# Folds with the value weights stationary, turned back by transposes; queries in pairs; the first piece copied by ScalarE

## The chip, the cores and the metric

The kernel runs on one core of one Trainium2 chip. The metric is the device time of one execution in microseconds (us). TensorE multiplies matrices and transposes, VectorE and ScalarE work elementwise and copy results out of PSUM, SyncE issues the transfers; the engines run side by side and wait for one another by semaphores.

## The reference

Eight graphs of 2048 nodes with 64 features pass four layers. Each layer is a residual attention over the edges of `adj`, followed by a layer norm:

```python
x = _layernorm(x + _L0_gnn_ref(x, adj, ...))  # "node" layer: one head, scores src[i] + dst[j]
x = _layernorm(x + _L1_gnn_ref(x, adj, ...))  # "line" layer: softmax along columns
x = _layernorm(x + _L2_gnn_ref(x, adj, ...))  # "attention" layer: four heads, q.k scores
x = _layernorm(x + _L3_gnn_ref(x, adj, ...))  # "cosine" layer: softmax along columns

# the attention layer
v = einsum('bnd,hdo->bhno', x, Wv) + bv;  q = ... Wq, bq;  k = ... Wk, bk
scores = leaky_relu(einsum('bhno,bhmo->bhnm', q, k) / sqrt(64), 0.2)
prop = softmax(scores + mask, axis=-1)
out = leaky_relu(mean(einsum('bhnm,bhmo->bhno', prop, v), axis=1), 0.2)
```

The kernel multiplies the attention weights with the nodes themselves (64 features) and applies `Wv` (or `W` of the node layer) to the result. This last step is called the fold.

## The kernel before

The eight graphs are done in four pairs; a pair runs through the four layers, the two graphs of a layer one after the other. A stage is one graph in one layer. The change lies in the class `Rows` and the functions `rows_tensor`, `rows_scalar` and `rows_vector`, which do the node layer (32 tiles per pair of graphs) and the attention layer (128 tiles: two graphs, four heads, 16 tiles). The column layers (line and cosine) are other functions.

A tile n is 128 rows of one head's 128 x 2048 attention matrix. In the attention layer it passes these steps, each engine doing its list in the order in which the code is written:

- scores: TensorE makes the scores of tile n+2 while it works on tile n (`scores(n + 2)`, L698): four matmuls of 512 columns from 64 rows, two on the lower and two on the upper 64 rows of its array, into four banks of PSUM.
- ScalarE takes them in two halves of 1024 columns through the leaky function (`leaky`, L809); VectorE adds the mask and finds the extreme, again in two halves (`add_mask`, L898); ScalarE takes the exponential with the row sums (`exp`, L818). In the node layer there are no scores matmuls, and leaky (L799) and mask (L888) are one instruction each.
- transposes: TensorE turns the tile in sixteen 128x128 transposes (`transposes`, L722), in four pieces of four; each piece goes into a bank of its own. The pieces are copied to `turned` by VectorE (`evacuate`, L909) and ScalarE (L829). In the attention layer ScalarE copies the second piece and VectorE the other three; in the node layer they take two each.
- product: for each pair of tiles sixteen matmuls (`product`, L736), the nodes' 64 features stationary, 256 columns of `turned` moving, eight of them in each of two later tiles. ScalarE copies the product to `folded_in` (`copy_product`, L838).
- fold: after eight tiles (a group g) eight matmuls (`fold`, L748), each with 128 columns of `folded_in` stationary and the 64 columns of the value weights moving. It stands in tile 8g+10, between that tile's transposes and its product; VectorE then divides by the row sums and adds to `mixed` (`mix`, L923, L928, L931) at the end of the same tile.
- query: at every odd tile of the first three heads one matmul of 256 columns (`next_query`, L710) makes the queries of two tiles of the next head, and ScalarE copies them with the bias (`copy_query`, L848).

Pieces, folds, queries and the preparations of the next stage share three banks of PSUM in a ring. `table` writes down the order of their use; the fourth user from any one gets the same bank and waits for the copy that empties it (`await_bank`). So within one tile the fourth piece of transposes waits for the copy of the first.

Beside the tiles run `side_tensor`, `side_scalar` and `side_vector`: the preparation of the next stage (among others the transposes L308) and the finish of the stage before (a chain of small steps f = 0, 1, ... on VectorE and ScalarE). `finish_at(k)` says from which tile, or half tile in the node layer, that chain is done in stage k.

Of the kernel before, what the change touches and what calls it, by code (L numbers as in the profile page):

```python
# [13 lines left out]
P = 128  # L14
BANK = 512
# [12 lines left out]
def build(nc, x, adj, w0, w0_t, a0, gamma, beta, w1, w1_t, b1, a1, ba1, a2, ba2,  # L28
# [10 lines left out]
    with ctx:  # L39
# [177 lines left out]
        def finish_at(k):  # L217

            return (0, 6, 0, 5, 1, 4, 0, 5)[k % PAIR]
# [68 lines left out]

        held = tmp_b[:, :, :].rearrange("p t d -> p (t d)")
# [302 lines left out]
        r_folded = sem("r_folded")  # L592
        r_sums = sem("r_sums")
# [3 lines left out]
        u_out = sem("u_out")  # L597

        class Rows:

            def __init__(self, q, heads):
# [10 lines left out]
                self.by_act = (1,) if heads else (1, 3)  # L612
                self.by_dve = (0, 2, 3) if heads else (0, 2)
                before = q * (2 * T * (2 + HEADS)) + (4 * T if heads else 0)
                self.act0 = before
                self.dve0 = 4 * self.n0 - before
# [9 lines left out]
            def evacuated(self, n, c):  # L626

                act = c in self.by_act
                mine = [k for k in range(4) if (k in self.by_act) == act]
# [3 lines left out]
            def query_count(self, p):  # L633

                s, pl = p * 2 // self.stage, p % (self.stage // 2)
                return self.u0 + s * ((HEADS - 1) * 8) + pl + 1

            def has_query(self, p):
                return self.heads and p % (self.stage // 2) < T * (HEADS - 1) // 2

            def table(self):
# [3 lines left out]
                for n in range(self.steps):  # L645
# [7 lines left out]
                    if n % 2 == 1 and self.has_query(n // 2):  # L653
                        order.append((("query", n // 2), (u_out, self.query_count(n // 2))))
                    for c in range(4):
# [23 lines left out]
        def rows_tensor(pe, r):  # L679
            heads, n0, p0 = r.heads, r.n0, r.p0  # L680

            def scores(n):
# [4 lines left out]
                if t % 2 == 0 and head > 0:  # L687
                    pe.wait_ge(u_out, r.query_count(s * (r.stage // 2) + (head - 1) * 8 + t // 2))
# [13 lines left out]
            def next_query(p):  # L702

                if not r.has_query(p):
                    return
                s, pl = p * 2 // r.stage, p % (r.stage // 2)
                head, q = pl // 8 + 1, pl % 8
                at = r.await_bank(pe, ("query", p))
# [625 lines left out]
```

## Time and profile before

| | us |
|---|---|
| median of three runs | 5871.78 (5869.8 to 5875.55) |
| the profiled execution | 5874.21 |
| its span, first to last instruction | 5872.4 |
| TensorE matmuls busy | 5247.7 (89%) |
| VectorE busy | 4520.0 (77%) |
| ScalarE busy | 4566.8 (78%) |

The profile covers one execution. A row of a timeline merges equal instructions that follow each other: when the first started (us from the start of the span), how long the group lasted, the engine, the line of the kernel, operation, output and inputs, shapes, the count, and in brackets the engine's idle time before it and what ended it. A matmul in float32 leaves two records. The ends of matmuls are modelled and a group's end overlaps the next one's start; the distance from start to start is what the group cost.

### The profile page before, as it was taken

How to read it: one execution, taken by the hardware profiler on the slowest of the kernel's cores; microseconds unless marked ns; L12 is line 12 of the kernel's file. 1: busy time of each engine (PE TensorE's matmuls, PEld its weight loads, DVE VectorE, ACT ScalarE, POOL GpSimd, SP SyncE). 2: the span in 40 equal slices, each digit the busy share in tenths (PEclk: the TensorE clock that was granted, in tenths of full speed). 3: DMA queues.
4: the chain of work that ended last, by engine and by line, in shares of the span. 5: the costliest groups of instructions: out<-in, count | busy, mean ns of one | idle time of the engine just before them, and what ended most of it. 6: DMA issues, size and time to landing. Idle time of an engine off the chain costs nothing. (4 is left out here: it accounts for less than half of the span.)

```text
span 5872.4 us, 91036 instructions
## 1 busy us (share of the span) xinstructions
PE 5247.7 (89%) x36652; PEld 3136.3 (53%) x36652; DVE 4520.0 (77%) x7116; ACT 4566.8 (78%) x4831; POOL 24.1 (0%) x16
## 2 busy tenths in 40 slices
PE   6789999987778999998777899999887789999987
PEld 5446666543544666654354466665435446666542
DVE  6877777778877777777888777777788877777778
ACT  6777777778878777777887878777788787777777
POOL 0000000000000000000000000000000000000000
PEclk9999999999989999999998999999999899999999
DMA  4200000000410000000041000000005100000000
GB/s 156 87 1 1 1 1 1 1 1 22 155 69 1 1 1 1 1 1 1 22 166 57 1 1 1 1 1 1 1 22 180 44 1 1 1 1 1 1 1 8
DMA packets 55395, 149.23 MB, mean 25 GB/s; under 512 B 38208, under 2 KB 38592, under 8 KB 38592
## 3 DMA queue, kind: packets, MB, share of 16 engines
q1 hardware_dynamic: 54976, 143.41, 7.1%
q8 instruction: 292, 4.78, 0.3%
q14 instruction: 127, 1.04, 0.1%
HBM read 139.20 MB, written 4.19 MB: 24 GB/s over the span
## 5 line engine op out<-in xcount | busy, mean ns | idle before, releaser
L909 DVE COPY turned<-ps 128x512 f32<-128x512 f32 x1792 | 1186.5, 688 | 780.6 <-PE ps L722 778.0
L722 PE MATMUL ps<-ident,probs 128*128 128x128 f32 x10240 | 1373.3, 283 | 197.7 <-ACT probs L818 97.4
L722 PEld LDWEIGHTS ps<-ident,probs 128*128 128x128 f32 x10240 | 1116.4, 142 | 747.2 <-issue 400.1
L809 ACT ACTIVATE probs<-ps,head_bias 128x1024 f32<-128x1024 f32 x1024 | 1088.7, 1113 | 487.6 <-PE ps L698 487.5
L818 ACT ACTIVATE probs<-probs,lowest 128x2048 f32<-128x2048 f32 x640 | 1287.9, 2012 | 0.6 <-DVE lowest L888 0.6
L736 PE MATMUL ps<-turned,nodes 128*64 128x256 f32 x10240 | 1263.5, 390 | 2.2 <-ACT turned L829 2.2
L698 PE MATMUL ps<-feat_t,query 64*128 64x512 f32 x4096 | 1122.5, 616 | 4.0 <-DVE lowest L1182 2.6
L736 PEld LDWEIGHTS ps<-turned,nodes 128*64 128x64 f32 x10240 | 688.8, 138 | 391.7 <-issue 79.7
L898 DVE CUSTOM_DVE_ANT_0 probs<-probs,mask,lowest 128x1024 f32<-128x1024 f32 x512 | 657.7, 1284 | 76.0 <-DVE lowest L898 2.5
L698 PEld LDWEIGHTS ps<-feat_t,query 64*128 64x128 f32 x4096 | 435.8, 187 | 382.1 <-issue 358.3
L898 DVE CUSTOM_DVE_ANT_0 probs<-probs,mask 128x1024 f32<-128x1024 f32 x512 | 622.5, 1216 | 5.3 <-ACT probs L809 5.3
L1040 PE MATMUL ps<-turned,v_norm 128*64 128x512 f32 x2048 | 555.4, 668 | 65.7 <-DVE v_norm L1153 58.0
L1013 PE MATMUL ps<-ident_b,mask 128*128 128x128 fp8e5 x4096 | 330.7, 231 | 252.8 <-DVE turned L1166 191.9
L1114 ACT ACTIVATE turned<-turned,lowest 128x2048 f32<-128x2048 f32 x256 | 509.9, 1992 | 49.3 <-DVE lowest L1182 49.2
L829 ACT ACTIVATE turned<-ps 128x512 f32<-128x512 f32 x768 | 451.5, 599 | 101.3 <-PE ps L722 101.1
L1013 PEld LDWEIGHTS ps<-ident_b,mask 128*128 128x128 fp8e5 x4096 | 251.3, 103 | 485.0 <-DVE turned L1166 323.1
L1166 DVE SCALAR_TENSOR_TENSOR turned<-ps,less_beta,probs 128x1024 f32<-128x1024 f32 x256 | 316.8, 1279 | 105.0 <-PE ps L1024 98.0
L1182 DVE CUSTOM_DVE_ANT_0 turned<-ps,turned,lowest 128x1024 f32<-128x1024 f32 x256 | 328.7, 1284 | 38.2 <-DVE lowest L1182 1.5
L1182 DVE CUSTOM_DVE_ANT_0 turned<-ps,turned 128x1024 f32<-128x1024 f32 x256 | 311.5, 1217 | 7.5 <-PE ps L1013 6.5
L888 DVE CUSTOM_DVE_ANT_0 probs<-probs,mask 128x2048 f32<-128x2048 f32 x128 | 292.6, 2286 | 7.5 <-ACT probs L799 6.6
L1090 ACT ACTIVATE turned<-query,row_bias 128x2048 f32<-128x2048 f32 x128 | 255.2, 1994 | 52.9 <-PE ps L1040 42.5
L1040 PEld LDWEIGHTS ps<-turned,v_norm 128*64 128x64 f32 x2048 | 135.7, 148 | 279.0 <-issue 188.7
(131 smaller groups left out, 3913.9 us busy)
## 6 DMA issues: line engine op xcount, KB each, us to landing
adj_in<-in_adj SPq DMA_DIRECT2D x128, 1024.0 KB, 4.8
nodes<-in_x SPq DMA_DIRECT2D x8, 512.0 KB, 4.0
out<-tmp_a SPq DMA_DIRECT2D x8, 512.0 KB, 3.9
wv_sb<-in_wv SPq DMA_DIRECT2D x2, 64.0 KB, 2.1
probs<-in_wq_t SPq DMA_DIRECT2D x2, 64.0 KB, 2.3
probs<-in_wk_t SPq DMA_DIRECT2D x2, 64.0 KB, 2.5
probs<-in_bv SPq DMA_DIRECT2D x1, 128.0 KB, 3.1
w_sb<-in_w SPq DMA_DIRECT2D x2, 32.0 KB, 2.0
```

Of the source, the lines that this page charges most:

```text
L698: mm = pe.matmul(ps[:, S0 + col:S0 + col + BANK], query[rows, head % 2, t * P:(t + 1) * P], feat_t[rows, s, col:col + BANK], start=True, s ...
L722: mm = pe.transpose(ps[:, at + u * P:at + (u + 1) * P], probs[:, r.slot(n), j * P:(j + 1) * P], ident[:])
L736: mm = pe.matmul(ps[half:half + D, O0:O0 + 2 * P], nodes[:, s, j, :], turned[:, p % 2, j, :], start=(j < 2), stop=(j >= T - 2))
L809: act.activation(probs[:, r.slot(n), cols], ps[:, S0 + hf * HALF:S0 + (hf + 1) * HALF], ACT.Prelu, bias=head_bias[:, s, t, head:head + 1], ...
L818: act.activation(probs[:, r.slot(n), :], probs[:, r.slot(n), :], ACT.Exp, bias=lowest[:, n % SLOTS, 1:2], scale=-1.0, accum_out=denom[:, t ...
L829: act.activation(turned[:, p % 2, 4 * c:4 * c + 4, (n % 2) * P:(n % 2 + 1) * P], ps[:, at:at + BANK].rearrange("p (a b) -> p a b", a=4), A ...
L898: dve.tensor_tensor_reduce(row, row, mask[:, s, t, hf * HALF:(hf + 1) * HALF], GROW, first, ALU.add, ALU.min, lowest[:, n % SLOTS, hf:hf + ...
L909: dve.tensor_copy(turned[:, p % 2, 4 * c:4 * c + 4, (n % 2) * P:(n % 2 + 1) * P], ps[:, at:at + BANK].rearrange("p (a b) -> p a b", a=4)). ...
L1013: mm = pe.matmul(ps[:, at + u * P:at + (u + 1) * P], mask_f[:, s, hf * 8 + u, t * P:(t + 1) * P], ident_b[:], start=(u % 4 == 0), stop=(u ...
L1040: mm = pe.matmul(ps[up * D:(up + 1) * D, C0 + bank * BANK:C0 + (bank + 1) * BANK], v_norm[:, n % GROUP, :], probs_t[:, n % GROUP, q * BANK ...
L1114: act.activation(probs_t[:, n % GROUP, :], probs_t[:, n % GROUP, :], ACT.Exp, bias=lowest[:, n % 2, 1:2], scale=-1.0, accum_out=denom[:, n ...
L1182: dve.tensor_tensor_reduce(dst, ps[:, at:at + HALF], dst, GROW, first, ALU.add, ALU.min, lowest[:, n % 2, hf:hf + 1]).then_inc(c_used, 1)
```

## The change

- The fold is two matmuls, each with the 64 columns of the value weights stationary and 512 columns of `folded_in` moving; the results lie in the lower and the upper 64 rows of one bank. It stands at the end of tile 8g+10, behind the product.
- ScalarE copies that bank to `fold_rows`, which is the memory of `part` (`copy_fold`, first thing in tile 8g+11).
- Four transposes turn it back into a second bank (`turn_back`), in tile 8g+11 behind that tile's transposes; VectorE's `mix` reads that bank, at the end of tile 8g+11. At the end of a layer, copy, transposes and mix follow the last fold directly.
- The finish of the first graph's node stage starts half a tile later (`finish_at`, 6 to 7).
- The queries of four tiles are made together, at every fourth tile: two matmuls, one on the lower and one on the upper 64 rows, into two banks of the ring; ScalarE's two copies follow each other.
- In the attention layer ScalarE copies the first piece and VectorE the other three; ScalarE's copy now stands between the two halves of `leaky`.

```diff
-            return (0, 6, 0, 5, 1, 4, 0, 5)[k % PAIR]
+            return (0, 7, 0, 5, 1, 4, 0, 5)[k % PAIR]
...
+        fold_rows = part[:, :, :].rearrange("p t d -> p (t d)")
...
+        CHUNKS = {False: ((0, 4), (4, 4), (8, 4), (12, 4)), True: ((0, 4), (4, 4), (8, 4), (12, 4))}
+        BY_ACT = {False: (1, 3), True: (0,)}
+        BY_DVE = {False: (0, 2), True: (1, 2, 3)}
...
-                self.by_act = (1,) if heads else (1, 3)
-                self.by_dve = (0, 2, 3) if heads else (0, 2)
...
+            def quad_of(self, n):
+
+                if not self.heads or n % GROUP != 1 or n % self.stage >= T * (HEADS - 1):
+                    return None
+                return n // GROUP
...
                     if n >= FOLD and n % FOLD == 2:
-                        order.append((("fold", n // FOLD - 1), (r_mixed, self.g0 + n // FOLD)))
-                order.append((("fold", self.steps // FOLD - 1), (r_mixed, self.g0 + self.steps // FOLD)))
+                        order.append((("fold", n // FOLD - 1), (r_fold_out, self.g0 + n // FOLD)))
+                    if n >= FOLD and n % FOLD == 3:
+                        order.append((("back", n // FOLD - 1), (r_mixed, self.g0 + n // FOLD)))
...
-            def next_query(p):
+            def next_query(n):
...
-                at = r.await_bank(pe, ("query", p))
-                cols = slice(q * 2 * P, (q + 1) * 2 * P)
-                pe.matmul(ps[:, at:at + 2 * P], mix_sb[0:D, head, :], feat_t[0:D, s, cols],
-                          start=True, stop=True).then_inc(u_made, 1)
+                ats = [r.await_bank(pe, ("query", m, up)) for up in range(2)]
+                for up in range(2):
+                    rows = slice(up * D, (up + 1) * D)
+                    cols = slice((t + 2 * up) * P, (t + 2 * up + 2) * P)
+                    pe.matmul(ps[:, ats[up]:ats[up] + 2 * P], mix_sb[rows, head + 1, :], feat_t[rows, s, cols],
+                              start=True, stop=True).then_inc(u_made, 1)
...
-                back = wv_sb[:, head * D:(head + 1) * D] if heads else w0_sb[:, 0:D]
-                for k in range(FOLD):
-                    mm = pe.matmul(ps[:, at + k * D:at + (k + 1) * D], folded_in[:, k * P:(k + 1) * P], back,
-                                   start=True, stop=True)
+                weights = wv_sb[:, head * D:(head + 1) * D] if heads else w0_sb[:, 0:D]
+                for hf in range(2):
+                    mm = pe.matmul(ps[hf * D:(hf + 1) * D, at:at + BANK], weights,
+                                   folded_in[:, hf * BANK:(hf + 1) * BANK], start=True, stop=True)
                 mm.then_inc(r_folded, 1)
+
+            def turn_back(g):
+
+                pe.wait_ge(r_fold_out, r.g0 + g + 1)
+                at = r.await_bank(pe, ("back", g))
+                dst = ps[:, at:at + BANK].rearrange("p (h u d) -> p u h d", h=2, u=GROUP)
+                for u in range(GROUP):
+                    mm = pe.transpose(dst[:, u], fold_rows[:, u * P:(u + 1) * P], ident[:])
+                mm.then_inc(r_fold_turned, 1)
...
+            def copy_fold(g):
+
+                at = r.at["fold", g]
+                act.wait_ge(r_folded, r.g0 + g + 1)
+                if r.g0 + g > 0:
+                    act.wait_ge(r_added, r.g0 + g)
+                act.activation(fold_rows, ps[:, at:at + BANK], ACT.Copy).then_inc(r_fold_out, 1)
...
-                leaky(n + 2)
-                for c in r.by_act:
-                    evacuate(n, c)
+                if heads:
+                    leaky(n + 2, (0,))
+                    for c in r.by_act:
+                        evacuate(n, c)
+                    leaky(n + 2, (1,))
...
-                dve.wait_ge(r_folded, r.g0 + g + 1)
+                dve.wait_ge(r_fold_turned, r.g0 + g + 1)
...
-                if n >= FOLD and n % FOLD == 2:
+                if n >= FOLD and n % FOLD == 3:
                     mix(n // FOLD - 1)
```

TensorE in tiles 8g+10 and 8g+11 of the attention layer, before: scores, transposes, fold, product, then query, scores, transposes, product.

```order
L698 MATMUL ps<-feat_t,query 128x512 x4
L722 MATMUL ps<-ident,probs 128x128 x16
L748 MATMUL ps<-wv_sb,folded_in 128x64 x8
L736 MATMUL ps<-turned,nodes 64x256 x8
L710 MATMUL ps<-feat_t,mix_sb 128x256
L698 MATMUL ps<-feat_t,query 128x512 x4
L722 MATMUL ps<-ident,probs 128x128 x16
L736 MATMUL ps<-turned,nodes 64x256 x8
```

The same two tiles after the change (line numbers of the changed kernel; L775 is the fold, L785 the transposes that turn it back, `part` the memory of `fold_rows`).

```order
L723 MATMUL ps<-feat_t,query 128x512 x4
L749 MATMUL ps<-ident,probs 128x128 x16
L763 MATMUL ps<-turned,nodes 64x256 x8
L775 MATMUL ps<-folded_in,wv_sb 64x512 x2
L723 MATMUL ps<-feat_t,query 128x512 x4
L749 MATMUL ps<-ident,probs 128x128 x16
L785 MATMUL ps<-ident,part 128x2x64 x4
L763 MATMUL ps<-turned,nodes 64x256 x8
```

The fold has moved behind the product and is two matmuls; four transposes stand in the next tile; the query has left that tile and stands, doubled, two tiles on.

ScalarE in the same two tiles, before: product copy, both halves of leaky, the second piece, the exponential; then query copy and the same again.

```order
L838 ACTIVATE folded_in<-ps 128x256
L809 ACTIVATE probs<-ps,head_bias 128x1024 x2
L829 ACTIVATE turned<-ps 128x4x128
L818 ACTIVATE probs,denom<-probs,lowest 128x2048
L848 ACTIVATE query<-ps,query_bias 128x256
L809 ACTIVATE probs<-ps,head_bias 128x1024 x2
```

After (L877 product copy, L847 leaky, L868 piece, L856 exponential, L886 the new copy of the fold):

```order
L877 ACTIVATE folded_in<-ps 128x256
L847 ACTIVATE probs<-ps,head_bias 128x1024
L868 ACTIVATE turned<-ps 128x4x128
L847 ACTIVATE probs<-ps,head_bias 128x1024
L856 ACTIVATE probs,denom<-probs,lowest 128x2048
L886 ACTIVATE part<-ps 128x512
L847 ACTIVATE probs<-ps,head_bias 128x1024
```

The piece has moved between the halves of leaky, and the fold's copy stands ahead of tile 8g+11's work.

## Rows read from the trace of the kernel before

**Rows 1.** The page: busy time of the engines; granted TensorE clock in 40 slices.
```profile
PE 5247.7 (89%) x36652; PEld 3136.3 (53%) x36652; DVE 4520.0 (77%) x7116; ACT 4566.8 (78%) x4831; POOL 24.1 (0%) x16
...
PEclk9999999999989999999998999999999899999999
```

**Rows 2.** Busy time by stretch: the last node layer, the last attention layer.
```profile
4413.00:4618.00 205.00, 158.21 (x1228) 113.14 (x1230) 182.93 (x226) 166.27 (x190) 0.00 (x0) 0.93 0.44 155
...
4800.00:5614.00 814.00, 804.39 (x5538) 498.00 (x5539) 609.57 (x978) 630.08 (x751) 2.90 (x1) 0.99 0.00 1
```

**Rows 3.** Timeline of TensorE, attention layer: start, duration, engine, line, shapes, count.
```profile
5007.43 1.99 PE L698 MATMUL ps<-feat_t,query 64*128 64x512 f32 x8
5009.34 2.10 PE L722 MATMUL ps<-ident,probs 128*128 128x128 f32 x16
5011.37 1.95 PE L736 MATMUL ps<-turned,nodes 128*64 128x256 f32 x16
5013.25 0.48 PE L710 MATMUL ps<-feat_t,mix_sb 64*128 64x256 f32 x1
5013.26 0.69 PE L698 MATMUL ps<-feat_t,query 64*128 64x512 f32 x1
...
5015.59 2.10 PE L722 MATMUL ps<-ident,probs 128*128 128x128 f32 x16
...
5021.41 2.10 PE L722 MATMUL ps<-ident,probs 128*128 128x128 f32 x16
5023.48 1.97 PE L748 MATMUL ps<-wv_sb,folded_in 128*128 128x64 f32 x16
5025.38 1.95 PE L736 MATMUL ps<-turned,nodes 128*64 128x256 f32 x16
```

**Rows 4.** Timeline of TensorE, cosine layer: four matmuls with 64 columns stationary.
```profile
5800.61 1.94 PE L1040 MATMUL ps<-turned,v_norm 128*64 128x512 f32 x8
5802.47 1.99 PE L1024 MATMUL ps<-feat_t 64*128 64x512 f32 x8
```

**Rows 5.** Timeline of TensorE: eight transposes of a line stage's finish, then scores.
```profile
4821.86 1.09 PE L431 MATMUL ps<-ident,tmp_b 128*128 128x128 f32 x8
4822.89 1.99 PE L698 MATMUL ps<-feat_t,query 64*128 64x512 f32 x8
```

**Rows 6.** Timeline of ScalarE and VectorE in the tiles of rows 3.
```profile
5008.66 2.13 ACT L809 ACTIVATE probs<-ps,head_bias 128x1024 f32<-128x1024 f32 x2 [0.74 <-PE ps L698]
...
5010.04 0.69 DVE L909 COPY turned<-ps 128x512 f32<-128x512 f32 x1 [1.08 <-PE ps L722]
...
5011.15 2.01 ACT L818 ACTIVATE probs<-probs,lowest 128x2048 f32<-128x2048 f32 x1
...
5013.04 0.21 ACT L818 ACTIVATION_READ_ACCUMULATOR probs<-probs,lowest 128x1 f32 x1
...
5013.98 0.47 ACT L848 ACTIVATE query<-ps,query_bias 128x256 f32<-128x256 f32 x1 [0.73 <-PE ps L710]
...
5014.92 2.12 ACT L809 ACTIVATE probs<-ps,head_bias 128x1024 f32<-128x1024 f32 x2 [0.46 <-PE ps L698]
```

**Rows 7.** Waits of TensorE, last attention layer: us in total, times, longest.
```profile
PE ps L722 <- DVE turned L909: 4.3, 6, 1.1
```

**Rows 8.** Timeline at an attention layer's end: the last fold and the mix.
```profile
5631.35 2.00 PE L748 MATMUL ps<-wv_sb,folded_in 128*128 128x64 f32 x16 [0.48 <-ACT folded_in L838]
...
5633.39 0.69 DVE L928 SCALAR_TENSOR_TENSOR part<-ps,inv 128x512 f32<-128x512 f32 x1 [5.80 <-PE ps L748]
...
5634.12 0.69 DVE L931 TENSOR_TENSOR mixed<-part,mixed 128x512 f32<-128x512 f32 x1
```

**Rows 9.** Timeline of ScalarE in a node layer: a plain tile; where a finish starts.
```profile
1595.68 1.09 ACT L829 ACTIVATE turned<-ps 128x512 f32<-128x512 f32 x2
...
1620.86 1.06 ACT L517 ACTIVATE tmp_b<-mixed 128x1024 f32<-128x1024 f32 x1 [2.19 <-DVE mixed L931]
```

**Rows 10.** The page's costliest groups: ScalarE's copies of pieces (mean 599 ns).
```profile
L829 ACT ACTIVATE turned<-ps 128x512 f32<-128x512 f32 x768 | 451.5, 599 | 101.3 <-PE ps L722 101.1
```

More of the change, by code:

```diff
@@ L628, in evacuated, with turned, query_count @@
                 act = c in self.by_act
-                mine = [k for k in range(4) if (k in self.by_act) == act]
+                mine = self.by_act if act else self.by_dve
                 at = (self.act0 if act else self.dve0) + n * len(mine) + mine.index(c) + 1
                 return (r_evac_act if act else r_evac_dve), at
[L633 to L639, printed above, removed]
+            def turned(self, n, chunks):
+                return self.turned0 + n * len(self.chunks) + chunks
+            def query_count(self, m, up):
+                s, ml = m * GROUP // self.stage, m % (self.stage // GROUP)
+                return self.u0 + s * ((HEADS - 1) * 8) + 2 * ml + up + 1
+            def quad_of(self, n):
+                if not self.heads or n % GROUP != 1 or n % self.stage >= T * (HEADS - 1):
+                    return None
+                return n // GROUP
             def table(self):
@@ L778, in tile @@
                     product(n // 2 - 1, range(0, 8) if n % 2 == 0 else range(8, 16))
+                if n >= FOLD and n % FOLD == 2:
+                    fold(n // FOLD - 1)
                 r.side(side_tensor, pe, n, 1)
@@ L801, in leaky @@
                     return
-                if t == 0 and head == 0:
+                if t == 0 and head == 0 and 0 in halves:
                     act.wait_ge(*out_by_unit[r.k0 + s, 4])
-                for hf in range(2):
+                for hf in halves:
                     if n >= SLOTS:
-                        act.wait_ge(r_turned, (n0 + n - SLOTS) * 4 + 2 + 2 * hf)
+                        act.wait_ge(r_turned, r.turned(n - SLOTS, len(r.chunks) if hf else r.half_chunks))
                     cols = slice(hf * HALF, (hf + 1) * HALF)
@@ L839, in copy_product, with copy_query @@
                                ACT.Copy).then_inc(r_prod_out, 1)
[L841 to L849 removed]
+            def copy_fold(g):
[4 more added lines that the diff above has]
+                act.activation(fold_rows, ps[:, at:at + BANK], ACT.Copy).then_inc(r_fold_out, 1)
+            def copy_query(n):
+                m = r.quad_of(n)
+                if m is None:
+                    return
+                s, head, t = r.place(m * GROUP)
+                for up in range(2):
+                    at = r.at["query", m, up]
+                    cols = slice((t + 2 * up) * P, (t + 2 * up + 2) * P)
+                    act.wait_ge(u_made, r.query_count(m, up))
+                    act.activation(query[:, (head + 1) % 2, cols], ps[:, at:at + 2 * P],
+                                   ACT.Identity, bias=query_bias[:, head + 1:head + 2]).then_inc(u_out, 1)
             def run(lead_next):
@@ L908, in evacuate @@
                     dve.wait_ge(r_product, p0 + p - 1)
-                dve.tensor_copy(turned[:, p % 2, 4 * c:4 * c + 4, (n % 2) * P:(n % 2 + 1) * P],
-                                ps[:, at:at + BANK].rearrange("p (a b) -> p a b", a=4)).then_inc(r_evac_dve, 1)
+                dve.tensor_copy(turned[:, p % 2, j0:j0 + size, (n % 2) * P:(n % 2 + 1) * P],
+                                ps[:, at:at + size * P].rearrange("p (a b) -> p a b", a=size)).then_inc(r_evac_dve, 1)
             def mix(g):
-                at = r.at[("fold", g)]
+                at = r.at["back", g]
                 s, head, t = r.place(g * FOLD)
@@ L947, in tile @@
                 r.side(side_vector, dve, n, 0)
-                for c in range(4):
-                    if c not in r.by_act:
-                        evacuate(n, c)
+                for c in r.by_dve:
+                    evacuate(n, c)
                 if not heads and n + 3 < r.steps:
```

80 lines of the change are left out of this document (46 added, 34 removed).

## The prediction

> **What bounds the kernel now.** I read the page first: TensorE is busy for 89% of the span, VectorE for 77%, ScalarE for 78%, and TensorE's granted clock is at or near its higher level, 2.4 GHz, nearly throughout [rows 1]. Such averages hide the stages, so the table by stretches came next. In the attention layer over four heads TensorE is busy for 804.39 of 814.00 us, VectorE for 609.57 and ScalarE for 630.08; in the node layer VectorE leads with 182.93 of 205.00 us [rows 2]. The four attention layers are alike and hold 4 x 814 = 3256 us, so what TensorE issues there is time, and what the other two do there is cover.
>
> The timeline of TensorE confirms it [rows 3]. I take the distance from one start to the next, because ends are modelled. A plain tile is scores 5007.43 to 5009.34 (1.91 us), transposes to 5011.37 (2.03), half a product to 5013.25 (1.88): 5.82 us with no wait. A tile with a query matmul takes 5013.25 to 5015.59 = 2.34 us up to its transposes, 0.43 more than a plain one. A tile with a fold has transposes of 2.07 and a fold from 5023.48 to 5025.38 = 1.90, so the fold costs 1.94 us. The costs simply add, which is what a bound engine looks like.
>
> **The change, part by part.**
>
> Query pairs. Now one matmul of 256 columns on the lower 64 rows stands at every odd tile of three heads: 8 x 3 x 2 batches = 48 per attention layer. A record of the scores, whose second matmul uses the upper 64 rows, starts 0.01 us after the query's first record [rows 3]: the two row halves run side by side, and the 0.43 us is what the lower half carries alone. The change puts two queries, one on each half, at every fourth tile. Both halves then carry 0.43 us, once for four tiles instead of twice: 24 pairs in the place of 48 single ones, so 24 x 0.43 = 10.3 us per layer go. From above: if the pair ran one after the other, nothing would be saved; I take the full value because the scores themselves are such pairs, four matmuls of 512 columns in 1.91 us.
>
> Folds. Removed: eight matmuls with sixteen weight loads of 128 columns, 1.94 us per eight tiles. Added: two matmuls of 512 columns with the value weights stationary, in the two column halves. The column layers have four of this form (128x64 weights, 512 columns) from 5800.61 to 5802.47 = 1.86 us, so two take 0.93 [rows 4]. Added too: four transposes. Eight with the same strided target take 4821.86 to 4822.89 = 1.03, so four take 0.52; sixteen plain ones take 2.03, so four take 0.51 [rows 3, 5]. The new matmuls stand behind a product of the same weight shape and the new transposes behind transposes, so I add nothing for a change of shape. Net 1.94 - 0.93 - 0.51 = 0.50 us, for fifteen of sixteen groups per layer (the last is below): 7.5 us.
>
> By the row a transpose costs 0.13 us. The Trainium skill, TensorE: Matmul & The Clock Gate, section Part 4: PE-mode transpose, gives about 275 ns for a 128x128 transpose inside a kernel; four would then be 1.10 us, the fold would save nothing (-0.09 us), and the total below would be 4 x 15 x 0.59 = 35 us worse, 5833. It speaks against the change, but here the trace disagrees by a factor of two and decides.
>
> What ScalarE gains in work. The new copy of a fold is a 128x512 copy out of PSUM, 599 ns [rows 10], at the head of tile 8g+11. Queued behind it are that tile's scores halves, the piece of transposes and the exponential. ScalarE ends its exponential just as the next tile's scores start (5013.04 + 0.21 = 5013.25), and starts on those scores only 1.23 us after the tile's start (5008.66 against 5007.43) [rows 3, 6]. The tile before holds the new fold, so it is 0.93 us longer and ScalarE is free early; the fold's copy fits into that 1.23 us. The cover is this wait for scores; without it 0.6 us x 60 folds = 36 us would show. Two query copies in one tile instead of one in each of two: the first starts 0.73 us after the query (5013.98 against 5013.25) and takes 0.47, and the scores of such a tile are taken up at 1.67 us (5014.92), so a second one fits between. I cost them at nothing; uncovered, 24 x 0.47 = 11 us per layer.
>
> First piece by ScalarE, between its two score halves. VectorE now starts the first piece 0.70 us after the transposes start (5010.04 against 5009.34) [rows 6]. ScalarE's first half runs from 1.23 to 2.3 us of the tile, the piece is ready at 1.91 + 0.70 = 2.61, so ScalarE idles 0.3 us, copies to 3.2, does the second half, and starts its exponential at about 4.2 instead of 3.72 (5011.15). It ends near 6.3, 2.1 later; the next transposes need it at 5.82 + 1.91 = 7.73. So 1.4 us of cover is left. The ring of three banks makes the fourth piece of transposes wait for the first one's copy: wanted at 1.91 + 1.52 = 3.43, free at 3.2 plus a short delay. That is the tightest place, with 0.1 to 0.2 us to spare. VectorE starts later (second piece) but has its own 1 us per tile.
>
> A gain beside it: where VectorE is late from a layer's normalization, the fourth piece now waits for it, 4.3 us per attention layer [rows 7]. With the first piece on ScalarE, VectorE's pieces are wanted only in the next tile, about 4 us later. Bounds 0 and 4.3; I take 3.0, since the delays are of 1 us each.
>
> Ends of layers. The last fold is followed by nothing that hides it: from its start to the mix 5631.35 to 5633.39 = 2.04 us [rows 8]. After: 0.93, a copy of 0.60, transposes 0.51, and about 0.2 for each of three hand-overs (VectorE's 0.70 after the first transposes, less their own 0.51), 2.6. That is 0.6 us for each of two layers per pair of batches: 1.2 us.
>
> Node layers. ScalarE there is back to back in plain tiles [rows 9], so each of three copies may show at 0.5 to 0.6 us. Against it, the normalization stretch is VectorE's, where ScalarE waits 2.19 us for the mixed rows anyway [rows 9], and the shorter fold frees TensorE. The mix comes a tile later, and the finish with it. Bounds -0.5 and +3.5 us per layer (three copies and one mix of 2 x 0.69 us [rows 8] uncovered); I take +1.0, near the cover.
>
> Sum per pair of batches: -10.3 - 7.5 - 3.0 + 1.2 + 1.0 = -18.6 us; four pairs: -74 us. The profiled execution took 5874.21 us for a span of 5872.4, the median is 5871.78; the span's 5872.4 - 74 and the median's 5871.8 - 74 give the same 5798 us.
>
> **The rivals.**
>
> A, the pair of queries doesn't overlap (or a bank of the ring holds it up): the 10.3 us goes, 4 x 8.3 = 33 us are left: 5839. For it: both matmuls wait for two of three banks. Against: those banks' copies end over 1 us before. If the fold's gain fails instead, 4 x 7.5 = 30 us go: 5828.
>
> B, slower: ScalarE becomes the bound of the attention tiles. Its place is the first piece, for which it now stops between the halves, and on which the fourth piece of transposes waits. It decides as soon as the copy starts 0.2 us later than I have it; the loss is then paid in each of 512 tiles. At 0.3 us a tile it is 154 us, against the gain of 74: 5952. The break-even is 74 / 512 = 0.14 us a tile. For it: 0.1 to 0.2 us of spare time. Against: ScalarE's work is 630 / 128 = 4.9 us a tile, and the wait of 0.3 makes 5.2 of 5.82 us.
>
> C, no difference: the new hand-overs on TensorE (two banks for a query, a bank for the turned fold, the copy) each stall it by about what was saved: 5865 or so. Each is named above with its cover, so it takes several at once.
>
> **How the numbers follow.** Forecast, with its own bounds of 5786 (all of the 4.3 us, node layers at -0.5) to 5815: 65%. A or the fold's part of it, 5815 to 5840: 20%. C: 5%. B: 6%, and 4% for a gain beyond 5786. The range is 5780 to 5840. A measurement here can tell about 0.2%, 12 us. Faster 0.89, same 0.05, slower 0.06.
>
> **What would show it.** Right: plain tiles still 5.82 us; pair tiles 6.25, one in four; the two fold matmuls followed 0.93 us later by scores, the four transposes followed 0.51 us later by the product; no wait of TensorE on ScalarE's copies; waits on VectorE's copies gone near the start of each batch. Wrong: plain tiles longer than 5.82 us with the fourth piece waiting for ScalarE (B); a pair tile of 6.7 us (A); node layers longer by over 3.5 us each.

## The result, and the profile after

The changed kernel takes 5766.35 us (median of four executions, 5761.6 to 5769.29) beside 5870.79 us for the kernel before on the same chip (5865.95 to 5875.55): a ratio of 0.9821 [0.9804, 0.9838]. It is faster by 104 us; the forecast was 74, and the time lies 14 us below the predicted range. The profiled execution took 5769.29 us with a span of 5767.5.

The page of the changed kernel first: the span, busy time by engine, ScalarE's copies of pieces among the costliest groups.

```profile
span 5767.5 us, 90091 instructions
...
PE 5129.1 (89%) x36012; PEld 3012.5 (52%) x36012; DVE 4472.7 (78%) x7116; ACT 4636.9 (80%) x4911; POOL 24.1 (0%) x16
...
L868 ACT ACTIVATE turned<-ps 128x512 f32<-128x512 f32 x768 | 451.7, 601 | 232.1 <-PE ps L749 232.0
```

Against [rows 1] TensorE has lost 119 us of busy time and 640 records and is still busy for 89%: it was the bound and it still is. ScalarE has gained 70 us of work. It still makes 768 copies of pieces of 0.60 us, but in front of them it now idles 232 us where it idled 101 [rows 10]: that is the stop between the two score halves.

Busy time by stretch, cut from the first to the last exponential of the last node layer and of the last attention layer; columns as in [rows 2].

```profile
4330.10:4541.00 210.90, 164.78 (x1198) 115.06 (x1200) 183.03 (x226) 166.84 (x192) 0.00 (x0) 0.88 0.43 150
4725.10:5507.40 782.30, 774.06 (x5418) 471.06 (x5416) 597.23 (x977) 644.79 (x767) 2.90 (x1) 1.00 0.00 1
```

Cut at the same two exponentials, the kernel before has 203.8 and 813.6 us. So the attention layer is 31.3 us shorter and the node layer 7.1 us longer, at a lower granted clock of TensorE (0.88 where before has 0.93); in a second profile of the changed kernel (run 9) that layer is only 1.3 us longer, so a single layer's figure says little. Over the whole span, after minus before by stretch:

| stretch (four of each) | forecast | measured |
|---|---|---|
| attention layers | -83 (4 x -20.8) | -125.4 (-31.2 to -31.4 each) |
| node layers | +4 | +16.1 (+2.1, +2.3, +4.7, +7.0) |
| ends, line and cosine layers | +5 | +4.4 |
| sum | -74 | -105 |

Two terms are mis-sized, with opposite signs; every other profile of a kernel with the new fold in the node layers shows the second one too (listed at run 7). The timeline of TensorE in the attention layer shows the first: a plain tile, a tile with a pair of queries, a fold, and the turn back one tile later (start, duration, line, count; compare [rows 3]).

```profile
4925.06 1.99 PE L723 MATMUL ps<-feat_t,query 64*128 64x512 f32 x8
4926.98 2.00 PE L749 MATMUL ps<-ident,probs 128*128 128x128 f32 x16
4928.91 1.95 PE L763 MATMUL ps<-turned,nodes 128*64 128x256 f32 x16
4930.78 0.70 PE L737 MATMUL ps<-feat_t,mix_sb 64*128 64x256 f32 x4
4931.32 1.88 PE L723 MATMUL ps<-feat_t,query 64*128 64x512 f32 x8
4933.14 2.00 PE L749 MATMUL ps<-ident,probs 128*128 128x128 f32 x16
...
4940.79 1.95 PE L763 MATMUL ps<-turned,nodes 128*64 128x256 f32 x16
4942.57 1.03 PE L775 MATMUL ps<-folded_in,wv_sb 128*64 128x512 f32 x4
4943.53 1.99 PE L723 MATMUL ps<-feat_t,query 64*128 64x512 f32 x8
4945.45 2.00 PE L749 MATMUL ps<-ident,probs 128*128 128x128 f32 x16
4947.41 0.63 PE L785 MATMUL ps<-ident,part 128*128 128x128 f32 x4
4947.97 1.95 PE L763 MATMUL ps<-turned,nodes 128*64 128x256 f32 x16
```

Scores (4925.06 to 4926.98) and product (4928.91 to 4930.78) take 1.92 and 1.87 us, as before. The sixteen transposes between them take 1.93 us, where [rows 3] have 2.03. No matmul of theirs was touched by the change. A plain tile is now 5.73 us (the median of the layer, and here 4925.06 to 4930.78 = 5.72), and the forecast had it stay at 5.82. That tenth of a microsecond occurs 512 times.

The same tile on ScalarE and VectorE (in brackets: idle time before, and what ended it):

```profile
4926.30 1.11 ACT L847 ACTIVATE probs<-ps,head_bias 128x1024 f32<-128x1024 f32 x1 [0.49 <-PE ps L723]
4927.67 0.60 ACT L868 ACTIVATE turned<-ps 128x512 f32<-128x512 f32 x1 [0.26 <-PE ps L749]
4928.16 1.11 ACT L847 ACTIVATE probs<-ps,head_bias 128x1024 f32<-128x1024 f32 x1
4929.16 2.01 ACT L856 ACTIVATE probs<-probs,lowest 128x2048 f32<-128x2048 f32 x1
...
4928.11 1.89 DVE L967 COPY turned<-ps 128x512 f32<-128x512 f32 x3 [1.26 <-PE ps L749]
```

ScalarE starts the first piece 0.69 us after the transposes start (4927.67 against 4926.98) and is through 0.60 us later, at +1.29. VectorE used to start it at +0.70 and, at 0.69 us a copy, was through at +1.39 [rows 6]. The difference of the two ends is the tenth that TensorE has won.

That the transposes of before waited for that copy can be seen only by cutting a window through them. Three windows open 1.46 us after a plain tile's first transpose: before, after, and half_copy (below). The first row of each is the last five transposes, from the twelfth on; the second is the product.

```profile
5010.60 0.84 PE L722 MATMUL ps<-ident,probs 128*128 128x128 f32 x5
5011.37 0.44 PE L736 MATMUL ps<-turned,nodes 128*64 128x256 f32 x2
```

```profile
4928.23 0.74 PE L749 MATMUL ps<-ident,probs 128*128 128x128 f32 x5
4928.91 0.44 PE L763 MATMUL ps<-turned,nodes 128*64 128x256 f32 x2
```

```profile
5139.63 0.71 PE L777 MATMUL ps<-ident,probs 128*128 128x128 f32 x5
5140.27 0.44 PE L791 MATMUL ps<-turned,nodes 128*64 128x256 f32 x2
```

The twelfth transpose starts 1.26, 1.25 and 1.26 us after the first (5010.60 - 5009.34; 4928.23 - 4926.98; 5139.63 - 5138.37): no difference so far. From it to the product takes 0.77 us before, 0.68 after, 0.64 with half a copy. All that differs lies at the start of the fourth piece, which uses the first piece's bank again. By single starts (medians of the last attention layer) the two distances from the twelfth transpose to the fourteenth are 0.184 and 0.164 us before, against 0.109 within a piece; after, they are 0.109 and 0.144; with half a copy both are 0.109.

TensorE's waits in the last attention layer of the changed kernel (us in total, times, longest):

```profile
PE ps L334 <- DVE adj_in L375: 4.1, 1, 4.1
PE ps L749 <- ACT probs L856: 1.7, 3, 0.9
PE ps L737 <- DVE turned L967: 1.3, 2, 0.9
PE ps L749 <- ACT turned L868: 1.2, 2, 0.9
```

The transposes' wait for VectorE's copies, 4.3 us [rows 7], is gone from that line. The queries wait 1.3 us for them now, and 1.2 us of waits on ScalarE's copies are new.

The second term: the node layer. The first fence is TensorE in the last node layer of the changed kernel; the second is the granted clock of the stretch 4509.00 to 4514.30 (the value in front of the last two).

```profile
4505.35 1.08 PE L775 MATMUL ps<-folded_in,w_sb 128*64 128x512 f32 x4
4509.01 5.38 PE L309 MATMUL ps<-ident,nodes 128*64 128x128 f32 x64 [2.58 <-DVE nodes L404]
4514.32 2.12 PE L749 MATMUL ps<-ident,probs 128*128 128x128 f32 x16
```

```profile
4509.00:4514.30 5.30, 5.29 (x64) 5.14 (x64) 0.69 (x1) 1.61 (x4) 0.00 (x0) 0.68 0.01 3
```

The same place in the kernel before: timeline, and the stretch of those transposes.

```profile
4590.88 3.80 PE L308 MATMUL ps<-ident,nodes 128*64 128x128 f32 x64
4594.61 2.12 PE L722 MATMUL ps<-ident,probs 128*128 128x128 f32 x16
```

```profile
4590.88:4594.60 3.72, 3.72 (x66) 3.38 (x62) 2.06 (x3) 1.44 (x3) 0.00 (x0) 1.00 0.43 176
```

The 64 records are 32 transposes, made as matmuls with the identity (two records each): the line layer's preparation, which reads the rows that the node layer's finish writes. Before, they start without a wait and take 3.73 us at the higher clock. After, the finish comes later (half a tile, by `finish_at`), TensorE waits 2.58 us for its last operation (L404), and then issues the transposes in 5.31 us at a granted clock of 0.68, a mean between the two levels (1.2 and 2.4 GHz). The wait and the slower transposes come to 4.2 us in this layer, which is 7.0 us longer. The wait stands in all four node layers, 9.2 us in all:

```profile
PE ps L309 <- DVE nodes L404: 9.2, 4, 2.6
```

The slow transposes stand in two of the four.

### The profile page after: what moved, and what is told of

Read it like the earlier page. It is cut to its first block and busy times, and to the rows that moved or that the text cites. A ratio compares the mean times of both kernels' runs of the same rounds, so it can differ in the third digit from the quotient of the medians.

```text
span 5767.5 us, 90091 instructions
## 1 busy us (share of the span) xinstructions
PE 5129.1 (89%) x36012; PEld 3012.5 (52%) x36012; DVE 4472.7 (78%) x7116; ACT 4636.9 (80%) x4911; POOL 24.1 (0%) x16
## 5 line engine op out<-in xcount | busy, mean ns | idle before, releaser
L967 DVE COPY turned<-ps 128x512 f32<-128x512 f32 x1792 | 1139.3, 685 | 718.3 <-PE ps L749 715.9
L749 PE MATMUL ps<-ident,probs 128*128 128x128 f32 x10240 | 1328.0, 282 | 192.1 <-ACT probs L856 94.8
L847 ACT ACTIVATE probs<-ps,head_bias 128x1024 f32<-128x1024 f32 x1024 | 1138.0, 1112 | 357.8 <-PE ps L723 347.8
L856 ACT ACTIVATE probs<-probs,lowest 128x2048 f32<-128x2048 f32 x640 | 1283.8, 2006 | 0.7 <-DVE lowest L945 0.6
L723 PE MATMUL ps<-feat_t,query 64*128 64x512 f32 x4096 | 1032.3, 615 | 4.0 <-DVE lowest L1239 2.6
L868 ACT ACTIVATE turned<-ps 128x512 f32<-128x512 f32 x768 | 451.7, 601 | 232.1 <-PE ps L749 232.0
L723 PEld LDWEIGHTS ps<-feat_t,query 64*128 64x128 f32 x4096 | 374.8, 188 | 441.4 <-issue 420.3
```

The lines of the kernel that those rows point to most:

```text
L723: mm = pe.matmul(ps[:, S0 + col:S0 + col + BANK], query[rows, head % 2, t * P:(t + 1) * P], feat_t[rows, s, col:col + BANK], start=True, s ...
L749: mm = pe.transpose(ps[:, at + u * P:at + (u + 1) * P], probs[:, r.slot(n), j * P:(j + 1) * P], ident[:])
L847: act.activation(probs[:, r.slot(n), cols], ps[:, S0 + hf * HALF:S0 + (hf + 1) * HALF], ACT.Prelu, bias=head_bias[:, s, t, head:head + 1], ...
L856: act.activation(probs[:, r.slot(n), :], probs[:, r.slot(n), :], ACT.Exp, bias=lowest[:, n % SLOTS, 1:2], scale=-1.0, accum_out=denom[:, t ...
L868: act.activation(turned[:, p % 2, j0:j0 + size, (n % 2) * P:(n % 2 + 1) * P], ps[:, at:at + size * P].rearrange("p (a b) -> p a b", a=size ...
L967: dve.tensor_copy(turned[:, p % 2, j0:j0 + size, (n % 2) * P:(n % 2 + 1) * P], ps[:, at:at + size * P].rearrange("p (a b) -> p a b", a=siz ...
```

## The experiments

Two questions: is the unforeseen 0.1 us a tile the first piece's copy (theory 1) or something else that the change brought (rival)? And is the node layers' 16 us the later finish, or the fold's copies? Runs 1 to 4, 5 to 8 and 9 to 12 were each made on one chip, beside the kernel before (medians 5873.85, 5875.1 and 5874.02 us). Stretches are compared as in the table above, each from one profiled execution. The runs' kernels hold these versions behind switches; the diffs here are shortened and written without the switches.

**Run 1: the first piece back on VectorE.** The changed kernel with one part undone:

```diff
-        BY_ACT = {False: (1, 3), True: (0,)}
-        BY_DVE = {False: (0, 2), True: (1, 2, 3)}
+        BY_ACT = {False: (1, 3), True: (1,)}
+        BY_DVE = {False: (0, 2), True: (0, 2, 3)}
...
-                if heads:
-                    leaky(n + 2, (0,))
-                    ...
+                leaky(n + 2)
+                for c in r.by_act:
+                    evacuate(n, c)
```

> The changed kernel with one part undone: VectorE copies the first piece again and ScalarE the second, behind both halves of leaky. Theory 1 (in the kernel before, the fourth piece of transposes waits in every attention tile, by 0.09 us, for VectorE's copy of the first piece, which takes 0.69 us where ScalarE's takes 0.60; the stall is too short for the profile to show as idle time): sixteen transposes go from 1.93 back to 2.03 us, a plain tile from 5.73 to 5.82 us, and with the late copies at the start of a batch an attention layer is 15 us longer: 5766 + 4 x 15 = 5826 us. Rival (the piece matters only where VectorE is late, as the prediction had it, and the 0.09 us per tile comes from the queries or the fold): plain tiles stay at 5.73 us, 5766 + 4 x 4 = 5782 us.

Measured: 5821.31 us (5813.89 to 5826.4), ratio 0.9912 [0.9898, 0.9927]. Transposes take 2.03 us again, a plain tile 5.82 (scores, transposes, product):

```profile
5132.56 1.99 PE L745 MATMUL ps<-feat_t,query 64*128 64x512 f32 x8
5134.48 2.10 PE L777 MATMUL ps<-ident,probs 128*128 128x128 f32 x16
5136.51 1.95 PE L791 MATMUL ps<-turned,nodes 128*64 128x256 f32 x16
```

The attention layers are 61.2 us shorter than before, where the changed kernel's are 125.4: half of the gain hangs on who copies one piece of four, and when.

**Run 2: that part alone.** The same lines, the other way round, in the kernel before.

> The kernel before with one part alone: ScalarE copies the first piece, between the halves of leaky; folds and queries as before. Theory 1: plain attention tiles 5.73 us, transposes 1.93, and 5871 - 4 x 15 = 5810 us. Rival (only the late copies are gained): plain tiles 5.82, 5871 - 4 x 4 = 5855 us.

Measured: 5820.73 us (5811.13 to 5828.02), 0.9911 [0.9897, 0.9926]. The transposes take 1.93 us, a plain tile 5.73, without any other part of the change:

```profile
5131.22 1.99 PE L745 MATMUL ps<-feat_t,query 64*128 64x512 f32 x8
5133.14 2.00 PE L777 MATMUL ps<-ident,probs 128*128 128x128 f32 x16
5135.07 1.95 PE L791 MATMUL ps<-turned,nodes 128*64 128x256 f32 x16
5136.95 1.99 PE L745 MATMUL ps<-feat_t,query 64*128 64x512 f32 x8
```

The attention layers lose 14.2 us each. 128 tiles x 0.095 us are 12.2 of these; the other 2 are what there is for the late copies of [rows 7], of which the forecast hoped for 3.0. The time is 11 us above the 5810 that theory 1 gave and 34 below the rival's 5855.

**Run 3: the query pairs alone.** In the kernel before:

```diff
-                if n % 2 == 1:
-                    next_query(n // 2)
+                next_query(n)
...
+                for up in range(2):
+                    pe.matmul(ps[:, ats[up]:ats[up] + 2 * P], mix_sb[rows, head + 1, :], feat_t[rows, s, cols],
```

> The kernel before with the queries in pairs alone. Both theories of the piece say that 24 x 0.43 us go from each attention layer and plain tiles stay at 5.82 us: 5871 - 41 = 5830 us. If the pair doesn't overlap: no change, 5871. If the 0.09 us per plain tile came from the queries: 5871 - 41 - 46 = 5784 us.

Measured: 5832.53 us (5829.41 to 5836.72), 0.9933 [0.9918, 0.9948]. The attention layers lose 41.0 us, 10.3 each; a plain tile stays at 5.82. The term of the forecast was 10.3.

**Run 4: the new fold alone.** In the kernel before:

```diff
+                if n >= FOLD and n % FOLD == 3:
+                    turn_back(n // FOLD - 1)
...
-                if n >= FOLD and n % FOLD == 2:
-                    fold(n // FOLD - 1)
...
+                if n >= FOLD and n % FOLD == 2:
+                    fold(n // FOLD - 1)
```

with `copy_fold`, the mix at `n % FOLD == 3` and `finish_at` of 7.

> The kernel before with the new fold alone, in both layers that have it. As the prediction had it: -7.5 us per attention layer, and +2.2 us per pair of batches for ends and node layers: 5871 - 21 = 5850 us. As the trace after the change suggests (fold 0.96 and four transposes 0.56 us, so -5.6 us per attention layer, and node layers and ends longer by about 5 us per pair): 5871 - 2 = 5869 us.

Measured: 5850.15 us (5845.81 to 5853.21), 0.9961 [0.9947, 0.9975]. The attention layers lose 21.8 us (5.5 each, forecast 7.5), the node layers gain 12.3: already here, with neither of the other parts, they grow. The stretches from an attention layer's end through the cosine layer to the next node layer are 10.9 us shorter in this profile; nothing in the change explains that, and it stays open (the same stretches are 5.9 us longer in run 2's profile and 7.7 shorter in run 5's, with kernels that leave them alone). That the sum of the forecast's terms (5850) came out is luck: two of its terms are off, one in each direction, and the rest is this stretch.

In the attention layers the three parts alone make -56.6 - 41.0 - 21.8 = -119.4 us, all together -125.4: they add up to within 6 us.

**Run 5: half of VectorE's first copy.** In the kernel before, the copy that theory 1 takes for the bound is made shorter, on the same engine (two of its four blocks aren't copied):

```diff
             def evacuate(n, c):
                 ...
+                if heads and c == 0:
+                    size = 2
```

> The kernel before, with VectorE's copy of the first piece in the attention layer reduced to two of its four blocks (the other two blocks of the product's input are left as they were); nothing else is moved. Theory 1 (the fourth piece of transposes waits in each tile for that copy): the copy is about 0.27 us shorter, the wait of 0.13 us between the twelfth and the thirteenth transpose goes, sixteen transposes take about 1.90 us, a plain tile 5.69: 5872 - 512 x 0.13 = 5805 us, and some us more from late copies. Rival (ScalarE's place or its lower load on PSUM makes the transposes faster, not the time at which the bank is free): plain tiles stay at 5.82 us, 5872 - 10 = 5862 us.

Measured: 5804.81 us (5804.49 to 5808.39), 0.9883 [0.9868, 0.9898]. The transposes take 1.90 us, a plain tile 5.69; the third of the three windows above shows where. VectorE's row for that copy:

```profile
5139.06 0.42 DVE L1009 COPY turned<-ps 128x256 f32<-128x256 f32 x1 [0.95 <-PE ps L777]
```

0.42 us where there were 0.69, and TensorE's pace follows. The attention layers lose 57.1 us, 9 less than 512 x 0.13 = 66; where the rest went was not followed up. That the time meets the 5805 expected is partly luck, since 12 us of this profile's gain lie in stretches that the edit doesn't touch. The tile's 0.13 us isn't: with runs 1 and 2 it settles the matter, the bank of the first piece was a wait in every attention tile of the kernel before. Of its 0.13 us the change takes away 0.10; some 0.035 are left (1.93 against 1.90), and taking those too wasn't tried.

**Run 6: ScalarE's first piece behind both score halves.** The changed kernel, with the copy where the forecast's rival B would put it:

```diff
-                    leaky(n + 2, (0,))
-                    for c in r.by_act:
-                        evacuate(n, c)
-                    leaky(n + 2, (1,))
+                    leaky(n + 2)
+                    for c in r.by_act:
+                        evacuate(n, c)
```

> The changed kernel with ScalarE's copy of the first piece moved behind both halves of leaky, where the second piece's copy was before; VectorE still copies the other three. Theory 1: the copy starts about 0.66 us later in every tile, the fourth piece of transposes waits that much longer, plain tiles grow from 5.73 to about 6.4 us: 5766 + 512 x 0.66 = 6104 us (rival B of the prediction, brought about on purpose). Rival (the bank isn't what the fourth piece waits for): plain tiles stay at 5.73, 5766 us.

Measured: 6070.13 us (6056.04 to 6072.54), 1.0329 [1.0313, 1.0344]. TensorE and ScalarE in one tile:

```profile
5131.84 1.53 PE L777 MATMUL ps<-ident,probs 128*128 128x128 f32 x12
5133.82 0.66 PE L777 MATMUL ps<-ident,probs 128*128 128x128 f32 x4 [0.45 <-ACT turned L907]
5134.40 1.95 PE L791 MATMUL ps<-turned,nodes 128*64 128x256 f32 x16
...
5133.17 0.60 ACT L907 ACTIVATE turned<-ps 128x512 f32<-128x512 f32 x1
```

The copy starts 1.33 us after the transposes instead of 0.69, and each attention tile is 0.63 us longer (6.36 for 5.73); 0.66 was expected, and the time is 304 us above the changed kernel's, where 338 were expected. Here the wait is long enough to be shown as idle time, with its releaser. So the order between the two halves of `leaky` is what keeps rival B away; the place that the prediction called the tightest is indeed that.

**Run 7: the node layer's fold as before.** The changed kernel; attention layers keep the new fold, node layers get the old one, mixed and finished at the old places:

```diff
-            return (0, 7, 0, 5, 1, 4, 0, 5)[k % PAIR]
+            return (0, 6, 0, 5, 1, 4, 0, 5)[k % PAIR]
...
+                if not heads and n >= FOLD and n % FOLD == 2:
+                    fold(n // FOLD - 1)
```

> The changed kernel with the fold of the node layer as before (eight matmuls, no copy, the mix in the same tile, the finish at the old half tile); the attention layer as changed. If the node layers' +16 us come from the new fold there: they go back to the times of before and the total is about 5766 - 16 = 5750 us. If they come from the granted clock or from what runs ahead of them: no change, 5766.

Measured: 5749.03 us (5742.54 to 5754.91), 0.9787 [0.9772, 0.9801]. The node layers are back to the times of before (-0.6 us in all), the attention layers keep -120.8. This version beats both kernels. In the ten profiles in which nothing else of the node layers is moved, they sort by their fold: with the old one they are -0.7 to +1.8 us off the kernel before in all (runs 2, 3, 5, 7 and 10), with the new one 12.3 to 19.0 us longer (runs 1, 4, 6, 9 and the changed kernel).

**Run 8: the same, but as late as the new fold.** Run 7 with the old fold and its mix one tile later in the node layers, and `finish_at` of 7:

```diff
-                if not heads and n >= FOLD and n % FOLD == 2:
+                if not heads and n >= FOLD and n % FOLD == 3:
                     fold(n // FOLD - 1)
```

> As the kernel with the old fold in the node layer, but fold and mix stand one tile later and the finish half a tile later, as in the changed kernel. If the lateness costs the 16 us (the finish's end meets the transposes that prepare the line layer, which wait for it): 5766, like the changed kernel. If ScalarE's copy and the transposes that turn the fold back cost them: 5750, like the kernel with the old fold in its old place.

Measured: 5767.6 us (5758.85 to 5772.92), 0.9822 [0.9805, 0.9838], node layers +5.8 in the profile.

**Runs 9 to 11: the changed kernel, run 7 and run 8 once more, on one chip.**

> The changed kernel itself, beside the three that follow on the same chip: 5766 us, node layers 16 us longer than before in all.

> The changed kernel with the node layer's fold as before, again: 5749 us, 17 less than the changed kernel, if the new fold in the node layer costs what the traces show.

> Old fold in the node layer, one tile later, finish half a tile later, again, because its trace (node layers +6 us) and its times (5768 us) disagree. If lateness alone costs: 5766. If ScalarE's copy and the turning back cost about half: 5757.

Measured:

| kernel | us | ratio | node layers |
|---|---|---|---|
| changed | 5770.34 (5767.35 to 5772.1) | 0.9823 [0.981, 0.9836] | +13.1 |
| old fold in the node layers | 5755.61 (5754.07 to 5756.96) | 0.9798 [0.9785, 0.9812] | +1.3 |
| the same, late | 5767.5 (5757.43 to 5772.66) | 0.9817 [0.9803, 0.983] | +9.5 |

Lateness alone, without the new fold's copies, brings the median to within 3 us of the changed kernel's. But the late version scatters over 15 us, and in both runs its profiled execution was the shortest of four, so its stretches show too little. It waits longer for the finish than the changed kernel does, 13.8 and 13.9 us in the four layers against 9.2 and 9.6, and yet its profiled node layers lose less: the length of the wait alone isn't the loss. How much of the 13 to 16 us the copies have beside the lateness isn't settled by these runs.

**Run 12: the line layer's preparation half a tile later.** The changed kernel, the finish where the change puts it, and what meets it moved:

```diff
-                return 21 + u // 2
+                return 22 + u // 2
```

> The changed kernel with the preparation of the line layer half a tile later in the node layer's second half (22 in place of 21), so that its transposes no longer stand where the finish of the first graph ends. If that meeting is what lateness costs: about 2.5 us per pair of batches less, 5756 us. If the lateness costs elsewhere (mix in a busy tile, clock): 5766 us or more.

Measured: 5759.79 us (5756.31 to 5761.78), 0.9804 [0.979, 0.9817]: 10.5 us less than the changed kernel beside it, and no execution of one lies within the times of the other. Node layers +7.0. The number was forecast, but the reason fell. The wait is still there:

```profile
4502.51 2.68 PE L315 MATMUL ps<-ident,nodes 128*64 128x128 f32 x32 [2.58 <-DVE nodes L410]
4505.12 2.87 PE L777 MATMUL ps<-ident,probs 128*128 128x128 f32 x16
```

The same 2.58 us, since the end of one tile and the start of the next adjoin. But 16 of the preparation's transposes (32 records), not 32, now stand between the wait and the next tile's own transposes. So the place of the preparation is worth 10 us of the time. The wait can't be what was won: it is 9.7 us in the four layers, as long as ever. That the shorter queue behind it is the reason is argued, not shown, and the node layers of the two profiles hold only 6 of the 10 us (+7.0 against +13.1).

## Why the prediction was wrong, point by point

**What bounds the kernel**: right. In the attention layers TensorE's order of work is the time, and every microsecond taken from it there is a microsecond of the span; ScalarE's 15 us more per layer show as 1.2 us of waits. "With no wait", said of a plain tile, was wrong (see the first piece).

**Query pairs**: right. 10.3 us per layer forecast, 10.3 alone, 9.7 by TensorE's starts in the whole change (268.4 to 258.7 us of scores and queries). The two halves do run side by side: a pair tile takes 6.16 us, 0.43 above a plain one.

**Folds**: nearly right. 7.5 us per layer forecast, 5.5 alone (run 4). The fold's own instructions went from 28.4 us per layer to 14.4 of folds and 8.4 of turning back: 1.90 us a group became 0.96 and 0.56 (4947.41 to 4947.97). But the half product ahead of the new fold takes only 1.78 us (4940.79 to 4942.57) in place of 1.87, and the transposes ahead of the turn back 1.96 in place of 1.93, as those ahead of the old fold took 2.07 in place of 2.03. By whole tiles that makes 1.94 - 0.87 - 0.59 = 0.48 us a group against the forecast 0.50, or 7.2 per layer. Where the other 1.7 us of run 4 went isn't shown; the waits on VectorE's copies are 1.2 us longer in its last attention layer than in the kernel before (4.9 against 3.7, both cut from the first to the last exponential).

The four transposes cost 0.14 us each. The Trainium skill, TensorE: Matmul & The Clock Gate, Part 4: PE-mode transpose, has about 275 ns; that agrees with the length of one transpose in the trace of before (273 ns, median of L722, its end modelled), not with the distance from one start to the next, which is what a group costs. The prediction's estimate of 1.10 us for four took a length for a distance.

**The first piece**: this is the step that failed. The prediction wrote that the fourth piece of transposes is "wanted at 1.91 + 1.52 = 3.43, free at 3.2" and had "0.1 to 0.2 us to spare". The 1.52 is three quarters of 2.03 us, as if four equal pieces filled that time. But the 2.03 had the wait in it. Without it the second transpose starts 0.165 us after the first and each further one after 0.109, so the fourth piece is wanted 1.36 us after the first transpose, and VectorE's copy freed the bank at 1.39. The copy by ScalarE was put at 1.29 quite rightly. So the edit wasn't a free one with a narrow margin: it removed a wait of 0.1 us in each of 512 tiles, 4 x 12.2 = 49 us, that I had booked as TensorE's own work. Rival B was this place seen from the other side: run 6 shows its price paid, 0.63 us a tile. Without this term the time would have stayed in the range: run 1, which undoes this part, takes 5821 us.

The trace could have told, but not by the rows shown. The timeline shows no idle time of TensorE there, and eight transposes of another place take 1.03 us [rows 5], half of the sixteen's 2.03 [rows 3], so the 2.03 looked like the engine's own pace. By single starts the eight are 0.165 us for the first, 0.109 for each of six, and 0.203 from the last to the next instruction; sixteen at that pace are 1.90, and what is over is the wait. With that pace [rows 6] would have given the rest: a copy that starts at +0.70 and lasts 0.69 ends at +1.39, later than the +1.36 at which the fourth piece is due. I used the copy's start, not its end.

The Trainium skill, Perfetto Trace Analysis, section Optimizing Scalar/DVE Operations, gives an overhead of about 125 ns on PSUM for VectorE and 51 ns for ScalarE; they lie 74 ns apart. The rows have 0.69 and 0.60 us for 128x512, 0.09 apart, which agrees in sign and nearly in size.

**Late copies of VectorE**: 3.0 forecast. TensorE's transposes lose 15.4 us per layer (262.7 to 247.3); less the 12.2, 3.2 remain; run 2 has 2.0. Right, as far as such differences can show it.

**Node layers**: wrong in size, +1.0 per layer forecast with bounds of -0.5 and +3.5 (three copies and a mix add up to 3.2), +4.0 measured on the mean (+3.3 in run 9) and +7.0 at worst. The prediction said that the mix comes a tile later, "and the finish with it", and costed the copies and the mix, but not who waits for the finish. It is the next layer's preparation, due in that very tile: 32 transposes that stood without a wait before. A step was moved later without a look at who reads its result, and the reader's place in the order was there to be read. That the lateness costs is shown (runs 8 and 11); how it does so, and what the copies add, stays open.

**Ends**: +1.2 per pair of graphs forecast; the stretches outside node and attention layers hold +4.4 in all. Too little to tell more.

With the first piece's 49 us and the node layers' 12 put in, the forecast's sum is -74 - 49 + 12 = -111 us; measured are -104.

## What to carry to other kernels

A burst of equal instructions that goes around a ring of banks may have a wait inside that no view shows as idle: set the end of the copy that frees a bank against the start of the instruction that needs it, for each turn of the ring, before taking the burst's length divided by its count for the engine's pace. The single starts give that pace. When a step comes later, look for the first reader of its result in the order, and for how much is queued behind that reader: run 12 won 10 us with half of that queue moved away and the wait as long as before, though what won them isn't shown. And a change that pays in one kind of layer need not be made in the other: leaving the node layer's fold alone was worth 15 us (run 10 beside run 9).

## What the runs showed of the hardware

- A wait of TensorE for a bank of 0.04 to 0.13 us per sixteen transposes lengthens the distance of single starts (0.184 and 0.164 us, or 0.144, instead of 0.109) and isn't shown as idle time; one of 0.45 us is.
- The same copy of 128x512 out of PSUM takes ScalarE 0.60 us and VectorE 0.69; on a bank that is waited for, those 0.09 us were 49 us of this kernel.
- After a wait of 2.58 us the granted clock of TensorE was 0.68 for 5.30 us, and 32 transposes (64 records) took 5.31 us; the same with no wait ahead of them took 3.73 at 1.00. Not every such wait is followed by it: in the third node layer, behind 1.76 us, they took 3.79, and in the fourth node layer of run 9, behind the same 2.58 us, 3.79 at 1.00:

```profile
4510.28 3.86 PE L309 MATMUL ps<-ident,nodes 128*64 128x128 f32 x64 [2.58 <-DVE nodes L404]
4514.07 2.12 PE L749 MATMUL ps<-ident,probs 128*128 128x128 f32 x16
```
